# Router weight loaded once and spread over the partitions by TensorE; two closing groups reordered

**Trace summary.** One profiled execution on the slowest core, in us unless ns is written; L12 is line 12 of the kernel. 1 busy time (PEld: TensorE's weight loads), 2 busy tenths in 40 slices (PEclk: granted clock), 3 DMA queues, 4 the chain that ended last, 5 costly groups with the idle time before them and its releaser, 6 DMA issues.

```text
span 255.4 us, 8018 instructions
## 1 busy us (share of the span) xinstructions
PE 216.1 (85%) x3508; PEld 120.2 (47%) x3508; DVE 152.9 (60%) x432; ACT 114.2 (45%) x124; POOL 40.9 (16%) x42
## 2 busy tenths in 40 slices
PE   3400498777999999999999999999999998699992
PEld 1300366467653545556555555555554554454330
DVE  3020794589989596929892889098839820391002
ACT  2200071323534377238533843384356437166772
POOL 5000472050230014001400140024003200100000
PEclk9999999999999999999999999999999999799998
DMA  5999999952098979999998999899975632248577
GB/s 98 222 207 212 401 346 368 325 206 85 22 316 301 330 262 369 376 339 312 351 404 284 325 373 343 280 345 364 371 259 223 242 153 96 86 166 325 226 298 303
DMA packets 19922, 69.69 MB, mean 273 GB/s; under 512 B 2398, under 2 KB 2784, under 8 KB 19888
## 3 DMA queue, kind: packets, MB, share of 16 engines
q1 hardware_dynamic: 19432, 68.82, 77.3%
q0 software_dynamic: 160, 0.30, 0.7%
q10 hardware_dynamic: 296, 0.07, 0.1%
HBM read 35.62 MB, written 33.55 MB: 271 GB/s over the span
## 4 chain that ended last, share of the span: by engine, by line
PE 66%; SPq 12%; issue 9%; DMA 7%; DVE 3%; POOL 1%; POOLq 1%; ACT 0%; DVEq 0%
PE out_ps L523 30%; PE p_ps L473 17%; SPq L164 11%; DMA x_sb<-in_x_dram 7%; PE out_ps L525 4%; PE p_ps L523 3%; PE p_ps L498 3%; PE p_ps L489 2%; PE p_ps L483 2%; DVE xT_sb L349 1%; PE out_ps L527 1%; PE p_ps L525 1%; DVE out_sb L457 1%; PE out_ps L529 1%; POOL logit_bias L224 1%
## 5 line engine op out<-in xcount | busy, mean ns | idle before, releaser
L523 PE MATMUL out_ps<-x_sb,aT_own 64*64 64x512 f32 x228 | 106.7, 600 | 0.1
L529 PE MATMUL out_ps<-x_sb,aT_own 64*64 64x512 f32 x228 | 106.8, 602 | 0.0
L527 PE MATMUL out_ps<-experts_sb,sT_sb 64*64 64x512 f32 x212 | 99.6, 604 | 0.4 <-issue 0.4
L525 PE MATMUL out_ps<-experts_sb,sT_sb 64*64 64x512 f32 x212 | 99.8, 604 | 0.0
L349 DVE STREAM_TRANSPOSE xT_sb<-x_sb 128x1024 f32<-128x1024 f32 x64 | 74.5, 1215 | 31.9 <-DMA x_sb<-in_x_dram 28.3
L264 ACT ACTIVATE out_sb<-out_ps,out_bias,w_sum 128x1024 f32<-128x1024 f32 (+1 forms) x57 | 65.9, 1191 | 51.4 <-PE out_ps L529 51.3
L473 PE MATMUL p_ps<-xT_sb,rT 32*64 32x256 f32 x2048 | 60.2, 378 | 2.4 <-issue 2.0
L473 PEld LDWEIGHTS p_ps<-xT_sb,rT 32*64 32x64 f32 x2048 | 47.1, 131 | 20.0 <-issue 14.2
L523 PEld LDWEIGHTS out_ps<-x_sb,aT_own 64*64 64x64 f32 x228 | 28.2, 134 | 50.0 <-issue 37.1
L227 POOL TENSOR_TENSOR z_halves<-z_halves 128x512 f32<-128x512 f32 x8 | 10.2, 1275 | 130.6 <-ACT z_halves L245 130.6
L529 PEld LDWEIGHTS out_ps<-x_sb,aT_own 64*64 64x64 f32 x228 | 28.2, 135 | 0.0
(11 more groups left out here) (102 smaller groups left out, 272.7 us busy)
## 6 DMA issues: line engine op xcount, KB each, us to landing
x_sb<-in_x_dram SPq DMA_DIRECT2D x64, 512.0 KB, 7.2
out_dram<-out_sb SPq DMA_DIRECT2D x62, 512.0 KB, 4.8
out_sb<-L_ffn_router_weight_dram SPq DMA_DIRECT2D x2, 512.0 KB
out_dram<-out_sb SPq DMA_DIRECT2D x4, 256.0 KB, 2.5
experts_sb<-n_L_ffn_expert_bias_dram SPq DMA_DIRECT2D x2, 256.0 KB, 12.0
out_sb<-in_L_cond_weight_dram POOLq DMA_DIRECT2D x2, 128.0 KB, 6.1
out_sb<-in_cond_dram SPq DMA_DIRECT2D x1, 64.0 KB, 1.8
out_sb<-in_L_cond_W_dram ACTq DMA_DIRECT2D x1, 64.0 KB
```

The source lines that it names most:

```text
L523: nc.tensor.matmul(into[low, to_a], aT_own[low, own, :], x_sb[low, s, to_a], start=first, stop=last)
L525: nc.tensor.matmul(into[low, to_b], sT[high, own_high, low], experts_sb[high, to_b], start=first, stop=last)
L527: nc.tensor.matmul(into[high, to_a], sT[low, own_low, high], experts_sb[low, to_a], start=first, stop=last)
L529: done = nc.tensor.matmul(into[high, to_b], aT_own[high, own, :], x_sb[high, s, to_b], start=first, stop=last)
```

**Old kernel.**

| | before |
|---|---|
| median of 3 runs | 258.19 us (257.14 to 261.79) |
| profiled execution | 257.23 us, span 255.4 us |
| mean granted TensorE clock | 0.99 |
| busy share of PE / VectorE / ScalarE / POOL | 85% / 60% / 45% / 16% |
| bytes by DMA, mean rate | 69.69 MB, 273 GB/s |
| chain that ended last | PE 66%, SyncE's queue 12%, issue 9%, DMA 7%, VectorE 3% |

**Computes.**

```python
h = gelu(cond @ W0 + b0); h = gelu(h @ W1 + b1)
att = softmax(h @ W2 + b2)                        # 128 x 8
agg_w = einsum('bk,koi->boi', att, weight)        # one 64 x 64 matrix for each sample
hidden = einsum('boi,bih->boh', agg_w, x) + (att @ bias_k)[:, :, None]
logits = hidden @ router_weight.T + router_bias   # 8192 tokens x 64 experts
scores = softmax(logits); topk_w = top_k(scores, 8)
w_dense = the 8 kept scores in their places, 0 elsewhere
out = x + hidden * topk_w.sum() + w_dense @ expert_bias
```

**Modification.** The router is loaded once, as 64 rows (`router_sb`). TensorE transposes it in eight blocks, ScalarE keeps the result (`rT_sb`), and four matmuls with selecting matrices (`select`, made by POOL from the identity) write each 32-row block to all four partition groups (`make_rT4`); ScalarE keeps them in `rT4`. The steps of the small softmax lie between these products. The router's sum is one VectorE reduction. The small terms and the early and late matrices use other PSUM banks, and the late products stand in another order. `b0` is issued ahead of `w1`. For the last group, both `make_half` come in a row, the pairs of group 5 and 6 follow in another order, and the transposed shares of the last two groups lie in the place of `xT_sb`.

Cut diff (semaphore declarations are left out):

```diff
+HC = H // P
...
-R_STEPS = 5
...
+        r_total = sb("r_total", [NE, 1])
...
-        router_rep = [out_sb[:, 1, :], out_sb[:, 2, :]]
+        router_sb = out_sb[0:NE, 1, :]
+        rT_sb = out_sb[:, 2, 0:HC * NE].rearrange("p (c e) -> p c e", c=HC)
+        select = out_sb[:, 2, HC * NE:].rearrange("p (b q r) -> p b q r", b=NQ, q=NQ)
...
-        r_part = zp_sb[0:Q].rearrange("p t (c e) -> p (t c) e", e=NE)
-        sT_last = xT_sb[:, 0].rearrange("p c t r -> p (c t r)")[:, 0:GT * P].rearrange("p (t n) -> p t n", t=GT)
+        sT_closing = xT_sb[:, 0].rearrange("p c t r -> p (c t r)")[:, 0:2 * GT * P].rearrange("p (w t n) -> p w t n", w=2, t=GT)
...
-        attT_ps, terms_ps = out_ps[0][:, 0:B], p_ps[:, 2 * BANK:2 * BANK + 2 * NE + NJ]
-        early_ps = p_ps[:, 0:2 * BANK]
-        late_ps = [out_ps[s // HH][:, BANK * (s % HH):BANK * (s % HH + 1)] for s in range(2 * HH)]
+        attT_ps, terms_ps = out_ps[0][:, 0:B], out_ps[0][:, BANK:BANK + 2 * NE + NJ]
+        late_ps = [out_ps[0][:, 0:BANK], out_ps[1][:, 0:BANK], out_ps[1][:, BANK:2 * BANK], out_ps[0][:, BANK:2 * BANK]]
...
-            return sT_last if g == NG - 1 else sT_sb[:]
+            return sT_closing[:, g - NG + 2] if g >= NG - 2 else sT_sb[:]
...
-            for part in range(2):
-                sp.dma_start(router_rep[part], router[Q * part:Q * part + Q, :].unsqueeze(0).to_broadcast([NQ, Q, H])).then_inc(router_loaded[part], 16)
+            sp.dma_start(router_sb, router).then_inc(router_loaded, 16)
...
+            pool.wait_ge(consts_set, 3)
+            pool.tensor_copy(select, ident[:].rearrange("p (b r) -> p b r", r=Q).unsqueeze(2).to_broadcast([P, NQ, NQ, Q])).then_inc(select_set, 1)
...
-            width = HB // 2
-            pool.wait_ge(rT4_ready, 2)
-            pool.tensor_tensor(r_part, rT4[0:Q, 0:width, :], rT4[0:Q, width:HB, :], ALU.add).then_inc(r_part_added, 1)
-            for n in range(1, R_STEPS):
-                width //= 2
-                pool.wait_ge(r_part_added, n)
-                pool.tensor_tensor(r_part[:, 0:width], r_part[:, 0:width], r_part[:, width:2 * width], ALU.add).then_inc(r_part_added, 1)
...
-                if 1 <= g < NG - 1:
+                if 1 <= g < NG - 2:
...
+            def keep_rT4(half):
+                act.wait_ge(rT4_done, half + 1)
+                nc.scalar.activation(rT4[:].rearrange("p (c b) e -> p b c e", b=NQ)[:, 2 * half:2 * half + 2],
+                                     p_ps[:, 2 * BANK * half:2 * BANK * (half + 1)].rearrange("p (b c e) -> p b c e", b=2, c=HC),
+                                     ACT.Copy).then_inc(rT4_kept, 1)
+
...
+            act.dma_start(b0_row, b0.unsqueeze(0)).then_inc(net_loaded[0], 16)
...
-            act.dma_start(b0_row, b0.unsqueeze(0)).then_inc(net_loaded[0], 16)
...
+            act.wait_ge(rT_done, 1)
+            nc.scalar.activation(rT_sb, p_ps[:, 0:BANK].rearrange("p (c e) -> p c e", c=HC), ACT.Copy).then_inc(rT_kept, 1)
...
+            keep_rT4(0)
...
+            keep_rT4(1)
...
-                                     early_ps[:, BANK * h:BANK * (h + 1)].rearrange("p (s a j) -> p s a j", s=GS // HH, a=OS),
+                                     out_ps[1][:, BANK * h:BANK * (h + 1)].rearrange("p (s a j) -> p s a j", s=GS // HH, a=OS),
...
-            keep_late(1)
...
-            keep_late(2)
-            keep_late(3)
+            for s in range(1, 4):
+                keep_late(s)
...
-            for g in range(1, NG):
+            for g in range(1, NG - 1):
...
-                if g == NG - 1:
-                    exponentials(g)
...
-                if g < NG - 1:
-                    exponentials(g)
+                exponentials(g)
...
+            keep_zp(NG - 1)
+            keep_pair(NG - 3, 2)
+            keep_z(NG - 1)
+            keep_sT(NG - 2, 0)
+            keep_sT(NG - 2, 1)
+            keep_pair(NG - 3, 3)
+            exponentials(NG - 1)
+            keep_pair(NG - 2, 0)
+            keep_pair(NG - 2, 1)
...
-            def turn_router(part):
-                dve.wait_ge(router_loaded[part], 16)
-                nc.vector.transpose(rT4[:, :, Q * part:Q * part + Q], router_rep[part].rearrange("p (c r) -> p c r", r=Q)).then_inc(rT4_ready, 1)
-
...
-            turn_router(0)
+            dve.wait_ge(router_loaded, 16)
+            nc.vector.tensor_reduce(r_total[:], router_sb, AX.X, ALU.add).then_inc(r_total_ready, 1)
...
-            turn_router(1)
...
+            def make_rT4(half):
+                for b in (2 * half, 2 * half + 1):
+                    last = nc.tensor.matmul(p_ps[:, BANK * b:BANK * (b + 1)], select[:, b].rearrange("p q r -> p (q r)"),
+                                            rT_sb.rearrange("p c e -> p (c e)"), start=True, stop=True)
+                last.then_inc(rT4_done, 1)
+
...
+                if s in (1, 2):
+                    pe.wait_ge(early_kept, s)
+                if s == 3:
+                    pe.wait_ge(small_kept, 1)
...
+            pe.wait_ge(router_loaded, 16)
+            for c in range(HC):
+                last = nc.tensor.transpose(p_ps[:, NE * c:NE * c + NE], router_sb[:, P * c:P * c + P], ident[0:NE, 0:NE])
+            last.then_inc(rT_done, 1)
...
+            pe.wait_ge(rT_kept, 1)
+            pe.wait_ge(select_set, 1)
+            make_rT4(0)
...
+            make_rT4(1)
...
-                last = nc.tensor.matmul(early_ps[:, P * s:P * s + P], w_rows[:, s, :, :].rearrange("p a i -> p (a i)"),
+                last = nc.tensor.matmul(out_ps[1][:, P * s:P * s + P], w_rows[:, s, :, :].rearrange("p a i -> p (a i)"),
...
-            make_late(1)
...
-            pe.wait_ge(r_part_added, R_STEPS)
-            nc.tensor.matmul(terms_ps[:, 0:NE], ones[0:Q, :], r_part[:, 0, :], start=True, stop=True).then_inc(small_done, 1)
-            make_late(2)
-            make_late(3)
-            pe.wait_ge(rT4_ready, 2)
-            pe.wait_ge(early_kept, HH)
-            pe.wait_ge(small_kept, 1)
+            pe.wait_ge(r_total_ready, 1)
+            nc.tensor.matmul(terms_ps[:, 0:NE], r_total[:].to_broadcast([NE, P]), ident[0:NE, 0:NE], start=True, stop=True).then_inc(small_done, 1)
+            for s in range(1, 4):
+                make_late(s)
+            pe.wait_ge(rT4_kept, 2)
...
-            for g in range(1, NG):
+            for g in range(1, NG - 1):
...
-                if g == NG - 1:
-                    make_logits(g)
...
-                if g < NG - 1:
-                    make_logits(g)
+                make_logits(g)
...
+            make_half(NG - 1, 0)
+            make_half(NG - 1, 1)
+            out_pair(NG - 3, 2)
+            pe.wait_ge(zp_kept, NG)
+            make_sT(NG - 2)
+            make_z(NG - 1)
+            out_pair(NG - 3, 3)
+            make_logits(NG - 1)
+            out_pair(NG - 2, 0)
+            out_pair(NG - 2, 1)
...
```

More of the change, by code:

```diff
@@ L111, in adaln_ffn_kernel @@
         mats_loaded = sem("mats_loaded")
-        router_loaded, rb_loaded = [sem("router_a_loaded"), sem("router_b_loaded")], sem("rb_loaded")
+        router_loaded, rb_loaded = sem("router_loaded"), sem("rb_loaded")
         experts_loaded = sem("experts_loaded")
@@ L120, in adaln_ffn_kernel @@
         attT_kept, early_diag, late_diag = sem("attT_kept"), sem("early_diag"), sem("late_diag")
-        rT4_ready, r_part_added = sem("rT4_ready"), sem("r_part_added")
+        rT_done, rT_kept = sem("rT_done"), sem("rT_kept")
+        rT4_done, rT4_kept = sem("rT4_done"), sem("rT4_kept")
+        select_set, r_total_ready = sem("select_set"), sem("r_total_ready")
         small_done, small_kept = sem("small_done"), sem("small_kept")
```

**Effect.** Run time went down by 7.6%.

| | before | after |
|---|---|---|
| median | 259.11 us (257.14 to 261.79, 4 runs) | 238.71 us (237.40 to 240.59, 4 runs) |
| ratio to before, 95% interval | 1 | 0.9242 (0.9137 to 0.9347) |
| profiled execution / its span | 257.23 / 255.4 us | 240.59 / 238.7 us |
| chain that ended last | PE 66%, SyncE's queue 12%, DMA 7% | PE 79%, SyncE's queue 5%, DMA 8% |

The kernel is 7.6% faster, 20 us by the medians. Some executions of a kernel come out a few per cent slower than its others, so a ratio here compares the faster ones only (261.79 us of the kernel before is left out of it), while medians and ranges take in all. The profiled execution after the change was the slowest of its four, so the two traces differ by 16.7 us of span only; what follows divides those 16.7 us.

The account below looks back on a forecast made before the run. The prediction took TensorE as the bound from about 50 us on, and the router's load ahead of that; 258.2 - 13 (start) - 1 (closing order) = 244.2 us, range 239 to 253 us.

Parts of the forecast that it names:

- the path named for the start: Kernel start: router's load, its second turning at 26.2 us, small softmax behind it on VectorE, transpose at 28.1, product at 38.4.
- All of this lies on the path that sets the end: Kernel start: router turnings, small softmax, its transpose and the first router product (38.4 us) were claimed to set the end.
- the low rate: Kernel start: DMA at 220 GB/s while the second router copy was under way, 410 GB/s after; replicating load taken as cause.
- The first term of the sum: Kernel start: first router product from 38.4 to 25.3 us (15.6 us earlier transpose, 2.5 us added), 13 us won.
- the 2.1 us estimated: Kernel start, TensorE: two 512-column selecting products, estimated from two 384-column products that took 1.56 us.
- The x that the forecast had there by 25 us: Kernel start: sixteen tiles of x (8.4 MB) at 410 GB/s, there about 21 us after the first.
- The closing term: Kernel end: TensorE busy 34.55 of 37 us from 213 us; new order wins at most 2.4 us, 1 us taken.

**Why the prediction was right in direction and short in size.**

The forecast was 244.2 us, range 239 to 253 us; 238.71 us was measured, 0.3 us below the range, which is less than the four executions differ by. The direction was right; the path named for the start was not the one that sets the end, and two terms were too small.

**Main cause: the form of the router's load held up x, and the router with it.** The old kernel brought four copies of each half of the router weight by one DMA whose outermost dimension was the four copies. With only that replaced by eight plain loads of 32 rows, same bytes and same places, the kernel took 246.25 us, ratio 0.960 (0.950 to 0.970). VectorE could begin on the second half of the router at 9.8 us in the place of 26.2 us, and the first router product began at 21.5 us in the place of 38.4 us. With those two old DMAs added to the changed kernel, into buffers that nothing read, the gain was nearly gone: 253.86 us, ratio 0.987. With the same unused bytes as plain loads it took 242.41 us, ratio 0.932.
What this moves is x of the second group of tiles. VectorE turns it right before it takes up the first logits, and in all eight traces the first logits came 5.67 or 5.68 us after its last wait for that x ended: at 54.49 and 48.82 us in the old kernel, 37.70 and 32.02 us in the changed one, 38.77 and 33.10 us with the plain loads alone, 55.85 and 50.18 us in the changed kernel with the two old DMAs added.
The Trainium skill, page "DMA: Bandwidth & Descriptors", section "Rules for kernel authors", says that the slowest dimension that isn't 1 sets how many DMA engines take part, so that a leading zero-stride broadcast of c copies stays on at most c of them. By that rule each old load ran on 4 engines. The traces agree: the two halves came 10.1 us apart (16.16 and 26.23 us) and only 2.6 us apart as plain loads (7.17 and 9.81 us). The records shown here don't name engines, so the number 4 itself is the page's, and no run shows on which engines x waited.

**The step that failed: "All of this lies on the path that sets the end".** The forecast had the start wait because the small softmax stood behind the turnings of the router on VectorE, and counted what the first router product would gain. With the softmax moved ahead of both turnings in the old kernel, its transpose came at 14.2 us in the place of 28.1 us, and the kernel took 259.28 us, ratio 1.013 (1.001 to 1.026). Nothing was won. In the changed kernel with the two old DMAs added the softmax ended at 10.7 us, VectorE waited 19.56 us for x, and the first router product came at 40.05 us. The forecast did say that x must come early as well, and that the replicating load caused the low rate. It took this for a condition; it was what moved the end. In the old kernel the two paths were equally late at the first router product: TensorE had finished the matrices at 38.4 us, VectorE the turning of the first group's x at 38.7 us. The first logits then stood behind x. The chain of waits of the old kernel had said it, as it leads to x of the second group and not to the softmax (start, us, what):

```profile
31.24 17.48 DMA x_sb<-in_x_dram
```

**The first term of the sum, 13 us, measured 16.8 us** at the first logits (54.49 to 37.70 us). It was worked out on the router's path, so that it came near is in part luck. That path did better than forecast: the first router product was to come at 25.3 us and came at 21.7 us. The small network ended at 9.2 us and not at 10.6 us, as its bias rows landed earlier, and the early matrices' products ran in 1.95 us in the place of 3.76 us; against this, each pair of the products that spread the router took longer than the 2.1 us estimated (3.78 and 2.84 us; the estimate came from a stretch in which TensorE was at its faster pace), and the transpose stood behind the first pair until 13.1 us. None of it set the first logits: with the plain loads alone the first router product came at 21.5 us, slightly earlier, and the first logits 1.1 us later. The x that the forecast had there by 25 us was only there at 31.9 us, 16.8 us earlier than the 48.7 us of the old kernel.

**The closing term, 1 us and at most 2.4 us, measured 4.7 us** from the seventh group's logits to the last product. The bound took TensorE's idle time as 2.4 us, because it ended the stretch at the start of the last product, 250.18 us, and not at its end, 250.77 us; the pause alone was 3.2 us. It also left out what came after the pause: the granted clock was 0.60 for 2.7 us and 0.94 for the next 10.3 us in the old kernel, and 1.00 from 206 to 216 us in the new one. By these numbers the low clock cost 0.40 x 2.7 + 0.06 x 10.3 = 1.7 us of full speed, an estimate, and with the pause 4.9 us, near the 4.7 us. With plain loads alone the kernel took 246.25 us, ratio 0.960 (0.950 to 0.970); with plain loads and the new closing order 239.47 us, ratio 0.917 (0.909 to 0.925). In the trace with plain loads alone the clock fell further, to 0.50 for 3.5 us and 0.70 for 4 us, and the same stretch took 54.9 us; with the new order added it took 48.9 us.

**TensorE's spreading of the router brought nothing that can be measured.** Plain loads and the new closing order, with VectorE still turning the router, took 239.47 us, ratio 0.917 (0.909 to 0.925), against 0.924 (0.914 to 0.935) for the whole change. It did send 0.8 MB less, and the first logits came 1.1 us earlier than with the plain loads alone (37.70 and 38.77 us), but in the time this does not show.

**4.5 us were given back in the middle of the profiled execution.** From the first logits to the seventh it took 141.7 us before and 146.3 us after. Three of the six stretches between are about 1.5 us longer each: from the second to the third logits (23.7 and 25.3 us), from the fifth to the sixth (25.6 and 27.0 us) and from the sixth to the seventh (24.5 and 26.0 us). In the second of them TensorE stopped for 1.89 us after 92 of the 128 instructions of one half of a group's router products, where the kernel has no wait; the trace names nothing that released it, so the cause is open (the row after the pause, then the window):

```profile
139.10 1.51 PE L481 MATMUL p_ps<-xT_sb,rT 32*64 32x256 f32 x36 [1.89 <-issue]
```

```profile
130.94:157.97 27.03, 25.14 (x436) 13.29 (x432) 18.33 (x53) 12.75 (x14) 3.92 (x3) 1.00 0.89 316
```

This was not tested alone, and the profiled execution was the slowest of the four of that kernel, so it may be smaller as a rule.

**What to carry to other kernels.**

Where a load replicates rows, look at its outermost dimension: write a small leading count of copies as separate plain loads. A slow load near the top of a queue can delay what is queued behind it, as x here, so follow the chain of waits to the data that arrives last before blaming the engine work between two waits. When you price a pause of TensorE in the midst of steady work, add the stretch at a lower granted clock that can follow it.

**What the runs showed of the hardware that was not expected.**

The rate while router copies were under way was about half the later one in both forms. With eight plain loads it was 248 GB/s from 5 to 10 us and 408 GB/s from 10 to 16 us; with the two loads 220 GB/s from 21 to 26 us. The form sets how long the low rate lasts, and the plain loads didn't lift it while they ran. Why it is low was not tried.

In the old kernel with the softmax moved ahead, TensorE was busy for 4.49 us from 16 to 21 us, did nothing from 26 to 31 us and was busy for only 2.96 us of the next seven, and the granted clock was 0.50 (1.2 GHz) from 26 to 38 us. The first 177 router products then spanned 6.75 us, where the old kernel's spanned 5.17 us; this may be part of the 1.3% by which that kernel was slower. The granted clock of the rows does not tell all of it at the start, so take durations too: it reads 1.00 from 26 to 38 us in the old kernel and from 10 to 21 us in the changed one, yet the sixteen instructions that make the early matrices took 3.76 us in the old kernel, behind 17.5 us in which TensorE was idle and one transpose, and 1.95 us in the changed one, behind 6.5 us of almost unbroken work. How the two go together is open.

```profile
26.00:31.00 5.00, 0.00 (x0) 0.00 (x0) 1.62 (x2) 0.00 (x0) 1.43 (x1) 0.50 1.00 362
31.00:38.00 7.00, 2.96 (x6) 1.67 (x6) 6.67 (x6) 0.99 (x2) 5.42 (x7) 0.50 0.98 366
```

The early matrices, in the old kernel and in the changed one:

```profile
29.76 3.76 PE L565 MATMUL p_ps<-sT_sb,out_sb 128*128 128x128 f32 x16 [1.20 <-POOL sT_sb L207]
...
16.00 1.95 PE L591 MATMUL out_ps<-sT_sb,out_sb 128*128 128x128 f32 x16
```
